# A graph network in one kernel: records written column by column, one target product per block, reordered hop fetches, shorter gather passes

### What is the reference?

```python
def _L0(x, edge_index, ...):            # gather, product, sum by target
    msg = x[src] @ W_msg + b_msg
    agg = segment_sum(msg, dst)
    out = agg + (x @ W_self + b_self)
    return out / max(norm(out), 1e-12)
def _L1(feat, weight, src, dst, etypes): # one of 16 products, by the edge's type
    out = segment_sum(feat[src] @ weight[etypes], dst)
def _L2(all_emb, edge_vals, edge_index, n_layers=3):
    emb = acc = all_emb
    for _ in range(n_layers):            # three hops with the same sparse matrix
        emb = segment_sum(edge_vals[:, None] * emb[src], dst)
        acc = acc + emb
    return acc / (n_layers + 1)
def _L3(x, edge_index, edge_attr, ...):  # an MLP on every edge
    x_source = x @ W_src.T + b_src
    x_target = x @ W_tgt.T + b_tgt
    combined = concat([x_source[src], x_target[tgt], edge_attr @ W_edge.T + b_edge])
    h = leaky_relu(combined @ W1.T + b1)
    h = leaky_relu(h @ W2.T + b2)
    e = relu((h @ W3.T + b3)[:, 0])
    return segment_sum(e[:, None] * x_source[src], tgt) + x_target
```

### What was edited?

`rec2_d` and `recx_d` are written in 13 pieces each, a column at a time, behind that column's two writes; what waited for 2 writes waits for 26. The last group of gathers in each of the two message passes has 4 gathers (`LAST`) where it had 8. At the border between hops the first three chunks are asked for before the wait for the embeddings, then the first four row gathers are issued, and the fourth chunk is asked for when the first of those gathers has landed; from the fifth chunk on a chunk's rows are asked for ahead of its matrix, where the order was the other way round. In the target stage one product of 128 columns per block takes the place of two of 64, ScalarE copies both halves out, and VectorE works from a copy in SBUF where it read PSUM.

```diff
--- before.py
+++ after.py
@@ -81,8 +81,9 @@
     EVS = 8
     RS = 9
     GQ = -(-TILES // G)
-    PER_SLOT = [len(range(r, GQ, R)) for r in range(R)]
-    assert NODE_BLOCKS - 1 <= (RS - 3) * G and GQ % (RS * R) >= R and GQ * G <= STEPS
+    LAST = TILES - (GQ - 1) * G
+    ROWS_OF = [sum(G if q < GQ - 1 else LAST for q in range(r, GQ, R)) for r in range(R)]
+    assert NODE_BLOCKS - 1 <= (RS - 3) * G and GQ % (RS * R) > R and GQ * G <= STEPS
 
     with ExitStack() as ctx:
         def sb(name, shape, dt=F32):
@@ -449,16 +450,16 @@
 
             tables(0, tab0, D)
 
-            sp.wait_ge(s_["win_ok"], 1)
-            sp.dma_start(rec2_d.rearrange("(p c) j -> p c j", c=NC), rec2f[:, :, 0:RW2]).then_inc(s_["rec2_out"], 16)
-            sp.dma_start(recx_d.rearrange("(p c) j -> p c j", c=NC), XR).then_inc(s_["rec2_out"], 16)
-
             def column_out(c, h):
 
                 sp.wait_ge(s_["stair_f"], c + 1)
                 sp.dma_start(rel_d[bass.ds(c * P, P), :], fld16[h]).then_inc(stair_o[h], 16)
                 sp.wait_ge(s_["stair_e"], c + 1)
                 sp.dma_start(attr_s[bass.ds(c * (P // G), P // G), :, :, :].rearrange("g q (t a) e -> (g q t) (a e)", t=2), eo[h]).then_inc(attr_o[h], 16)
+                if isinstance(c, int) and c == 0:
+                    sp.wait_ge(s_["win_ok"], 1)
+                for to, piece in ((rec2_d, rec2f[:, bass.ds(c, 1), 0:RW2]), (recx_d, XR[:, bass.ds(c, 1), :])):
+                    sp.dma_start(to.rearrange("(p c) j -> p c j", c=NC)[:, bass.ds(c, 1), :], piece).then_inc(s_["rec2_out"], 16)
 
             column_turns(sp, column_out)
             for h in range(2):
@@ -479,7 +480,7 @@
                 sp.dma_start(recs, rec2_d[bass.ds(t0, P), :]).then_inc(s_["recs_in"], 16)
                 sp.dma_start(recx, recx_d[bass.ds(t0, P), :]).then_inc(s_["recs_in"], 16)
 
-            sp.wait_ge(s_["rec2_out"], 32)
+            sp.wait_ge(s_["rec2_out"], 32 * NC)
             for h in range(2):
                 sp.wait_ge(tab_out[h], 16 * NJ)
             sp.wait_ge(s_["tix_ok"], 1)
@@ -566,10 +567,11 @@
 
                 def group(q, k):
 
+                    rows = LAST if isinstance(q, int) and q == GQ - 1 else G
                     pool.wait_ge(s_["idx_ok"], q + (n * GQ + 1))
                     if not isinstance(q, int):
                         pool.sem_inc(s_["gathers_begun"], 1)
-                    for u in range(G):
+                    for u in range(rows):
                         at = (k % RS * G + u) * D
                         pool.indirect_dma_start(ring[:, at:at + D], None, table,
                                                 bass.IndirectOffsetOnAxis(ap=idx[:, k % R, u:u + 1], axis=0)).then_inc(gather_ok[k % R], 16)
@@ -584,7 +586,7 @@
             for h in range(2):
                 pool.wait_ge(tab_out[h], 16 * NJ)
 
-            pool.wait_ge(s_["rec2_out"], 32)
+            pool.wait_ge(s_["rec2_out"], 32 * NC)
             gathers(0, tab0)
             for h in range(2):
                 pool.wait_ge(tab_out[h], 32 * NJ)
@@ -608,19 +610,17 @@
             pool.wait_ge(s_["recs_in"], 32 * (NCH + 1))
             for m in range(NH):
                 if m > 0:
-                    matrix_fetch(m * NCH)
-                    matrix_fetch(m * NCH + 1)
+                    for c in range(BUFS - 1):
+                        matrix_fetch(m * NCH + c)
                 pool.wait_ge(s_["emb_out"], 16 * (m + 1))
-                hop_rows(m * NCH)
-                if m > 0:
-                    matrix_fetch(m * NCH + 2)
-                for c in range(1, BUFS):
+                for c in range(BUFS):
                     hop_rows(m * NCH + c)
                 if m > 0:
-                    matrix_fetch(m * NCH + 3)
+                    pool.wait_ge(ev_in[m * NCH % EVS], (m * NCH // EVS + 1) * 16)
+                    matrix_fetch(m * NCH + BUFS - 1)
                 for c in range(BUFS, NCH):
+                    hop_rows(m * NCH + c)
                     matrix_fetch(m * NCH + c)
-                    hop_rows(m * NCH + c)
             for (h, q), count in LAST_OUT:
                 pool.wait_ge(tab3_out[h][q], count)
             with pool.Fori(0, NG // R) as i:
@@ -851,7 +851,9 @@
             def target_move(j):
 
                 act.wait_ge(s_["tgt_ps"], j + 1)
-                act.copy(TMP[:, j * BG * D:(j + 1) * BG * D], ps[4 + j % 2][:, 0:BG * D]).then_inc(s_["tgt_a"], 1)
+                both = ps[4 + j % 2][:].rearrange("p (b t f) -> p t b f", b=BG, t=2)
+                act.copy(AG[:, j * BG * D:(j + 1) * BG * D].rearrange("p (b f) -> p b f", b=BG), both[:, 1]).then_inc(s_["tgt_d"], 1)
+                act.copy(TMP[:, j * BG * D:(j + 1) * BG * D].rearrange("p (b f) -> p b f", b=BG), both[:, 0]).then_inc(s_["tgt_a"], 1)
 
             source_stationary(0)
             for j in range(NJ):
@@ -1040,7 +1042,8 @@
                         pe.reg_load(regs, slotR[0:1, bass.ds(i * (R * G) + r * G, G)])
                         at = [pe.snap(x_, min_val=0, max_val=(RS * G - 1) * D) for x_ in regs]
                         if not (isinstance(i, int) and i * R + r >= GQ):
-                            pe.wait_ge(gather_ok[r], i * (16 * G) + (n * PER_SLOT[r] + 1) * 16 * G)
+                            rows = LAST if isinstance(i, int) and i * R + r == GQ - 1 else G
+                            pe.wait_ge(gather_ok[r], i * (16 * G) + (n * ROWS_OF[r] + rows) * 16)
                         pe.wait_ge(s_["S_ok"], i * R + n * NG + r + 1)
 
                         wait(pe, s_["acc_ok"], (i * R + n * NG + r - 1) * G)
@@ -1136,12 +1139,9 @@
                 if j + 1 == LN_SPLIT // BG:
                     last_turn(j + 1)
             for j in range(NJ):
-                wait(pe, s_["tgt_d"], j - 1)
                 wait(pe, s_["tgt_a"], j - 1)
-                for t in (1, 0):
-                    for b in range(BG):
-                        ins = pe.matmul(ps[4 + 2 * t + j % 2][:, b * D:(b + 1) * D], HTall[0:DA, j, b * P:(b + 1) * P],
-                                        W4[:, (2 + t) * D:(3 + t) * D], start=True, stop=True)
+                for b in range(BG):
+                    ins = pe.matmul(ps[4 + j % 2][:, b * 2 * D:(b + 1) * 2 * D], HTall[0:DA, j, b * P:(b + 1) * P], W4[:, 2 * D:4 * D], start=True, stop=True)
                 ins.then_inc(s_["tgt_ps"], 1)
             pe.wait_ge(s_["web_in"], 16 * 3)
             gv = gat.rearrange("p r (k f) -> p r k f", f=2 * D)
@@ -1152,7 +1152,7 @@
                 wait(pe, s_["h1_ok"], g - 1)
                 pe.wait_ge(attr_in[r], (i + 1) * 16)
                 pe.matmul(ps[h][:], Web[:].rearrange("p t f -> p (t f)"), attrT[:, r, :], start=True, stop=True)
-                pe.wait_ge(gather_ok[r], i * (16 * G) + (EDGE * PER_SLOT[r] + 1) * 16 * G)
+                pe.wait_ge(gather_ok[r], i * (16 * G) + (EDGE * ROWS_OF[r] + G) * 16)
                 for k in range(G):
                     q, t = k // 2, k % 2
                     pe.matmul(ps[h][t * D:(t + 1) * D, q * P:(q + 1) * P], gv[:, r, k, D:2 * D], ident[:],
@@ -1540,7 +1540,7 @@
                 dve.wait_ge(s_["acc_ok"], (n + 1) * NG * G)
 
 
-            dve.wait_ge(s_["rec2_out"], 32)
+            dve.wait_ge(s_["rec2_out"], 32 * NC)
             for h in range(2):
                 dve.wait_ge(stair_o[h], 16 * (NC // 2 + 2 - h))
                 dve.wait_ge(attr_o[h], 16 * (NC // 2 + 2 - h))
@@ -1604,13 +1604,11 @@
             chain(dve.memset(attrT, 1.0))
             dve.sem_inc(s_["ones_ok"], 1)
             for j in range(NJ):
-                part = ps[6 + j % 2][:, 0:BG * D]
                 rest = AG[:, j * BG * D:(j + 1) * BG * D]
                 first, second, third = [T3[:, x_, j * BG * D:(j + 1) * BG * D] for x_ in range(3)]
-                dve.wait_ge(s_["tgt_ps"], j + 1)
-                chain(dve.tensor_copy(first, part))
-                chain(dve.tensor_tensor(rest, part, first, ALU.subtract))
-                dve.sem_inc(s_["tgt_d"], 1)
+                dve.wait_ge(s_["tgt_d"], j + 1)
+                chain(dve.tensor_copy(first, rest))
+                chain(dve.tensor_tensor(rest, rest, first, ALU.subtract))
                 chain(dve.tensor_copy(second, rest))
                 chain(dve.tensor_tensor(rest, rest, second, ALU.subtract))
                 chain(dve.tensor_copy(third, rest))
```

### Where does the old version spend its time?

The page is one execution under the profiler, slowest core; times in us unless marked ns, Lnnn a source line. Parts: engine busy times, 40 slices in busy tenths (PEclk is TensorE's granted clock), DMA queues, the critical chain, the costliest instruction groups (busy, mean ns, idle before and its releaser), DMA issues.

```text
span 7871.7 us, 139499 instructions
## 1 busy us (share of the span) xinstructions
PE 5673.0 (72%) x43392; PEld 4327.3 (55%) x43393; DVE 4813.6 (61%) x10722; ACT 1520.0 (19%) x4267; POOL 5018.2 (64%) x5289
## 2 busy tenths in 40 slices
PE   3677676766666666666666588888877777877777
PEld 2666665666645656656656433333465555555555
DVE  6778888888866888888887300000155555555555
ACT  2111111111131111111111000000133333333332
POOL 0777777777726777777777432323167777777776
PEclk6566656566676666665666699999866666666666
DMA  6455454555544555554554499999623332333332
GB/s 211 79 83 83 86 85 86 84 87 84 87 138 105 86 83 86 83 85 84 86 87 82 181 422 394 423 391 423 285 76 81 81 82 81 82 81 82 81 82 69
DMA packets 806303, 1074.33 MB, mean 136 GB/s; under 512 B 623183, under 2 KB 661468, under 8 KB 782894
## 3 DMA queue, kind: packets, MB, share of 16 engines
q0 software_dynamic: 190704, 696.80, 28.7%
q1 hardware_dynamic: 609429, 362.13, 22.2%
q10 hardware_dynamic: 5684, 9.22, 0.4%
HBM read 931.97 MB, written 260.90 MB: 152 GB/s over the span
## 4 chain that ended last, share of the span: by engine, by line
POOL 42%; issue 22%; DMA 15%; PE 13%; DVE 6%; DVEq 1%; ACT 1%; POOLq 0%; SPq 0%; ACTq 0%
POOL arena L574 26%; POOL arena L631 16%; DMA ev<-emb_d,dvI 9%; DMA arena<-tab,idx 4%; PE ps L1048 4%; PE ps L1104 4%; PE ps L1030 2%; DVE arena L1513 1%; DVE ps L1510 1%; DVE arena L1511 1%; PE ps L1143 1%; POOL arena L604 1%; DMA tab<-arena 1%; DVE pair L1470 0%; DVEq L1462 0%
## 5 line engine op out<-in xcount | busy, mean ns | idle before, releaser
L574 POOL DMA_INDIRECT arena<-tab,idx x3232 | 3058.8, 946 | 1170.5 <-issue 1123.6
L631 POOL DMA_INDIRECT arena<-tab,idx x1664 | 1583.4, 952 | 619.0 <-issue 583.8
L1048 PE MATMUL ps<-arena 128*128 x6656 | 1303.8, 378 | 867.5 <-DMA arena<-tab,idx 795.5
L1048 PEld LDWEIGHTS ps<-arena 128*128 128x128 f32 x6656 | 1242.5, 288 | 938.1 <-issue 936.9
L1030 PE MATMUL ps<-arena 128*64 128x98 f32 x15872 | 1305.0, 339 | 478.3 <-DVE arena L1513 472.7
L1030 PEld LDWEIGHTS ps<-arena 128*64 128x64 f32 x15872 | 1104.6, 199 | 626.3 <-DVE arena L1513 564.8
L1104 PE MATMUL ps<-arena,ev 128*64 128x512 f32 (+1 forms) x4836 | 1038.7, 575 | 172.0 <-DMA ev<-emb_d,dvI 171.6
L1511 DVE TENSOR_TENSOR arena<-arena,ps 128x784 f32<-128x784 f32 x992 | 955.5, 963 | 0.0
L1510 DVE TENSOR_TENSOR ps<-arena,ps 128x512 f32<-128x512 f32 x992 | 683.1, 689 | 420.8 <-PE ps L1030 420.2
L1104 PEld LDWEIGHTS ps<-arena,ev 128*64 128x64 f32 x4836 | 435.6, 138 | 774.8 <-issue 598.6
L1456 DVE TENSOR_TENSOR arena<-relT,ps 128x1024 f32<-128x1024 f32 x624 | 758.3, 1215 | 76.5 <-issue 73.4
(11 more groups left out here) (290 smaller groups left out, 4690.8 us busy)
## 6 DMA issues: line engine op xcount, KB each, us to landing
B_d<-arena SPq DMA_DIRECT2D x248, 784.0 KB
arena<-tab,idx POOLq DMA_INDIRECT x4896
arena<-rel_d SPq DMA_DIRECT2D x208, 256.0 KB, 3.4
tab<-arena SPq DMA_DIRECT2D x26, 1024.0 KB, 3.9
ev<-recx_d SPq DMA_DIRECT2D x63, 256.0 KB
arena<-B_d SPq DMA_DIRECT2D x4, 3136.0 KB, 14.1
arena<-rec_d SPq DMA_DIRECT2D x63, 194.0 KB
arena<-attr_s SPq DMA_DIRECT2D x208, 32.0 KB
```

The source lines that it names most:

```text
L574: pool.indirect_dma_start(ring[:, at:at + D], None, table, bass.IndirectOffsetOnAxis(ap=idx[:, k % R, u:u + 1], axis=0)).then_inc(gather_o ...
L631: pool.indirect_dma_start(gat[:, r, k * 2 * D:(k + 1) * 2 * D], None, tab3, bass.IndirectOffsetOnAxis(ap=idx[:, r, k:k + 1], axis=0)).then ...
L1048: ins = pe.matmul(ps[6 + r % 2][:, k * D:(k + 1) * D], S[:, r % 2, k, :], ring[:, bass.ds(at[k], D)], start=True, stop=True)
```

### How long did it take before?

| | |
|---|---|
| median of 3 runs | 7867.68 us (7863.66 to 7867.88) |
| the profiled execution's own time | 7873.5 us |
| its span | 7871.7 us |
| TensorE busy | 5673.0 us (72%) |
| GpSimd busy | 5018.2 us (64%) |
| VectorE busy | 4813.6 us (61%) |
| ScalarE busy | 1520.0 us (19%) |
| chain that ended last | POOL 42%, issue 22%, DMA 15%, PE 13%, DVE 6% |

### Faster or slower?

The kernel needs nearly the same time, 0.35% less.

| | before | after |
|---|---|---|
| median | 7867.88 us (7863.66 to 7872.63, 7 runs) | 7839.8 us (7836.64 to 7847.55, 7 runs) |
| ratio | | 0.9965, 95% interval 0.9953 to 0.9977 |
| span of the profiled execution | 7871.7 us | 7838.0 us |

The kernel became faster by 28 us, 0.35%.

What follows compares the result with a forecast made beforehand. Stages had different limits: column writes at the start, GpSimd in the message passes, waits for embeddings at hop borders, TensorE then VectorE in the target stage. Savings of 8 + 10 + 5 + 16 = 39 us gave 7829 us, range 7812 to 7850.

Steps and rivals of the forecast that it cites:

- the start: Start stage: splitting the record writes into 26 pieces removes a stall of about 16 us, half given back; 8 us saved.
- the shorter passes: Two message passes, limited by GpSimd: each ends four gathers earlier, 8 gathers at 1.31 us, 10 us saved.
- the hop borders: Two hop borders: one more large matrix fetch runs inside GpSimd's idle 22.11 us; about 2.5 us a border, 5 us saved.
- the target stage: Target stage: TensorE falls from 44.47 to about 22 us, VectorE then limits at 28 us; 16 us saved, counting in full.
- a way to a slower kernel: Start: four small writes a turn stretch all 13 columns by over 4 us each, target gain eaten; ends near 7885 us.

### Why was the prediction right or wrong?

The forecast was 7829 us in a range of 7812 to 7850, as the sum of four terms of 8, 10, 5 and 16 us. The measured 7839.8 us lie in the range, 11 us above the forecast. The terms did worse than the sum. With each part alone the start gave 2.8 us for 8, the shorter passes 7.0 for 10, the hop borders cost 6.0 where 5 were to be gained, and the target stage gave 20.7 for 16. That the total came out as near as it did is in part luck: the largest term was too small and the three others were too large.

The main cause of the gain is the target stage. With that part alone the kernel took 7844.8 us against 7865.49, 20.7 of the 28 us. Three things make it up, and each is in the traces:

- TensorE needed 44.47 us for 208 passes of 64 columns and needs 22.39 us for 104 passes of 128. The forecast of 22 us was right.
- VectorE then limits, as forecast. From TensorE's start to VectorE's last cast the forecast said 28 us, and it is 28.15. What it left out is that the old stage didn't end with TensorE's 44.47 us either: VectorE's last block ended 46.7 us after TensorE's start. So the term is 18.6 us and not 16. The 28 us came out by two errors that cancel: VectorE took 1.98 us a block and not 2.2, as three of its five operations take 0.29 us in most blocks and not 0.42, but it began 2.4 us after TensorE.
- The forecast said that the stage's end counts in full because GpSimd fills four groups of buffers and then waits for it. It did. In six kernels with the old stage that wait was 30.0 to 34.6 us, in the two with the new one 8.6 and 8.4, and the time from the first gather of the edge stage to the end of the span went from 2159.6 to 2162.3 us down to 2138.9 and 2139.2, about 21 us. The 2 to 3 us beyond the 18.6 lie between VectorE's end and GpSimd's next gather, and their cause is open.

The term of the message passes, 8 gathers at 1.31 us or 10 us, was right for one pass only. With the shorter passes alone the kernel took 7858.53 us against 7865.49 (ratio 0.998 to 0.9999). The step that failed is that both passes end four gathers earlier because GpSimd limits them. Pass 0 ends on VectorE and TensorE, in whose chain the last gathers don't stand: from its first gather to that of pass 1 it took 2178.6 to 2184.6 us in six kernels with all gathers, and 2178.4 and 2179.6 us in the two with four less. Pass 1 does end on the gathers, and it became 7.7 us shorter in the mean: four gathers at 1.25 us, and a last gather that lands after 3.0 us where it took 4.8 to 5.1.

The term of the start, 8 us, failed at its first step. The stall of 19.03 us was read as time lost, of which half could be had back. It was not lost time: the DMA engines moved bytes at 386 GB/s during it. With the writes spread over the columns, the gathers of records in the chain of waits took 6.0 to 7.7 us where they had taken 4.7 and 5.0, a turn took 5.8 us where it had taken about 4.6, and the whole stretch of 67 us ran at 301 GB/s where it had run at 299. With the record writes alone changed the first gather came 1.1 us earlier and the kernel took 7862.65 us against 7865.49 (ratio 0.9984 to 1.0002). The forecast looked for the cost in the issuing queue and took it for half of the stall. But the four issues of a turn took 0.3 to 1.3 us each, at most 2.3 us of its 5.8; the cost was in the transfers, and it took nearly all of the stall. At 1.2 us a turn it was far from the over 4 us with which the forecast saw a way to a slower kernel.

The term of the hop borders, 5 us gained, had the wrong sign. The forecast took GpSimd's idle 22 us for a gap in which a fetch is free. But an idle GpSimd is not an idle DMA engine. A fetch asked for there took about 20.9 us to land, and in the same gap the write of the embeddings goes out, 1664 KB, on which the next hop hangs. With a third chunk asked for ahead of it the write took 11.7 us where it had taken 6.0. Not all DMA engines were busy for so long: in the first 5 us of the write their busy share was 0.86, in the last 6 us 0.11, with the last packets of fetch and write going by one or two at a time. The write seems to wait for the few engines that still have a backlog of the fetch; that it is these engines is inferred from the shares. With the border's new order alone, hops 1 and 2 took 401.4 and 402.5 us where they had taken 395.5 and 399.0, hop 3 gave 2.2 us back, and the kernel took 7871.83 us against 7867.64 (ratio 0.9997 to 1.0016, so the cost stands on the traces and not on this time). With only the order within the hop changed, the write took 6.1 us and the hops 395.1 and 399.9 us, so the cost lies at the border. The Trainium skill says in "DMA: Bandwidth & Descriptors", section "Issuing engines are not separate DMA queues", that transfers started by ScalarE, SyncE or GpSimd run on the same 16 DMA engines and interleave. The traces agree: the write is issued from ScalarE's queue and the fetch from GpSimd's, packets of both were under way in the same microseconds, and with the fetch ahead of it the write took 5.7 us longer.

The four parts, each alone, come to -20.7, +6.0, -2.8 and -7.0 us, together -24.5, where the whole change gave -28.1. The difference of 3.6 us is within the intervals of the parts, some 7 us to either side each. A kernel with the other three parts and the old hop border was not run; what it would gain stays open.

### What carries over to other kernels?

Before a transfer is moved into an engine's idle time, look at what the DMA engines do in that time and which transfer there others wait for: a large prefetch ahead of a smaller write on the critical path can hold the write for as long as any part of the prefetch is under way, even when the DMA engines are mostly idle by then. A cut in an engine's work shortens a stage only if the stage's end hangs on that engine: look at the end of each pass in the chain of waits, and not at a mean pace over both. A long wait for a transfer at a high rate is work that comes back elsewhere if it is only spread out. A shorter producer stage pays in full where the bound engine has run out of buffers and waits for its end, and the length of that wait bounds how much.

### What did the runs show of the hardware?

A product of 64 f32 columns cost as much as one of 128 here: 208 passes in 44.47 us are 214 ns each, and 104 passes in 22.39 us are 215 ns each, both with a weight load of 65x128 ahead of every pass and at a granted clock of 0.50, the 1.2 GHz level. Half as many products was the gain, and wider ones were free. The Trainium skill says in "TensorE: Matmul & The Clock Gate", section "LDWEIGHTS (loading the stationary operand)", that a load's time goes by the number of its columns, whatever the rows. The traces fit that: the load was 128 columns wide in both kernels, and the pass time didn't change. No run here varied the rows of the load.

A write of 1664 KB from SBUF to HBM, shared out over the 16 DMA engines, took 6.0 to 6.1 us where a fetch asked for 17 us ahead of it was all but done, and 11.7 us where one had been asked for 11 to 12 us ahead (first border, three kernels each; with the whole change the second border was milder, 10.3 us from the write to the row gather). In the second case the engines were busy to 0.11 for its last 6 us.

VectorE's cast of 128x256 from f32 to bf16 took 0.42 us from PSUM and 0.29 us from SBUF.
